# A two-adapter residual kernel on TensorE: the fourth slot's stores go to GpSimd's queue, and ScalarE's order of work is changed at both ends

## The diff under test

Three things change. From tile 15 on, GpSimd waits for each tile's copy and stores the fourth slot through its own queue, with its own semaphore; ScalarE's queue stores only the third slot, and SyncE's last waits count accordingly. From tile 15 on, ScalarE copies a finished tile to `z_tile` ahead of the high parts that it prepares for later tiles; its store is issued behind both. The second half of the trio's third group is moved out of PSUM by ScalarE and no longer by VectorE, so VectorE's first low part waits for one move fewer on its own engine, and the second half of the first tile's high part waits for ScalarE's moves.

```diff
@@ -177,6 +177,7 @@
         z_ready = sem("z_ready")
         z_copied = sem("z_copied")
         z_stored = [sem(f"z_stored{i}") for i in range(Z_RING)]
+        pool_stored = sem("pool_stored")
         ended = sem("ended")
 
         def head_f(start, width=1, rows=BATCH):
@@ -318,7 +319,10 @@
 
             def stored(last):
                 for buf in range(Z_RING):
-                    sp.wait_ge(z_stored[buf], 16 * SLOTS * ((last - buf) // Z_RING + 1))
+                    held = range(buf, last + 1, Z_RING)
+                    by_pool = sum(t + 1 >= MIN_TILES for t in held)
+                    sp.wait_ge(z_stored[buf], 16 * (SLOTS * len(held) - by_pool))
+                sp.wait_ge(pool_stored, 16 * (last + 2 - MIN_TILES))
 
             def store_from(t):
                 store(t)
@@ -415,6 +419,22 @@
                         weights_from(k + 1)
                     pool.sem_inc(ended, 1)
             weights_from(1)
+
+
+            n_tiles = total(pool, 0, MIN_TILES, MAX_TILES)
+
+            def store_fourth_from(t):
+                to = pool.value_load(out_row[0:1, SLOTS * t + SLOTS - 1:SLOTS * t + SLOTS], min_val=0,
+                                     max_val=(BATCH + ALL_SLOTS - 1) * CH)
+                pool.wait_ge(z_copied, t + 1)
+                pool.dma_start(out[bass.ds(to, CH), :],
+                               z_tile[P - CH:P, t % Z_RING, :]).then_inc(pool_stored, 16)
+                if t + 1 == MAX_TILES:
+                    return
+                with pool.If(n_tiles > t + 1):
+                    store_fourth_from(t + 1)
+                    pool.sem_inc(ended, 1)
+            store_fourth_from(MIN_TILES - 1)
             pool.sem_inc(ended, 1)
 
         @prog.scalar
@@ -470,7 +490,7 @@
             def store_rest(t, to):
 
                 act.wait_ge(z_copied, t + 1)
-                for j in range(SLOTS // 2, SLOTS):
+                for j in range(SLOTS // 2, SLOTS - 1):
                     act.dma_start(out[bass.ds(to[j], CH), :],
                                   z_tile[j * CH:(j + 1) * CH, t % Z_RING, :]).then_inc(z_stored[t % Z_RING], 16)
 
@@ -481,17 +501,25 @@
                 nc.scalar.copy(by_chunk(u_hi[:, t % U_RING, :]), u_raw[:, :, bass.ds(start, P)]
                                ).then_inc(u_hi_ready, 1)
 
-            def step(t, start, new):
+            def parts_ahead(t, start, new):
 
                 if t + 2 < MAX_TILES:
                     u_high(t + 2, start)
                 if t + 3 < MAX_TILES:
                     hi_of(t + 3, new)
+                    return numbers(ENG.Activation, t + 3)[0]
+                return None, None
+
+            def step(t, start, new):
+
+                ahead = parts_ahead(t, start, new)
                 z_out(t)
-                return numbers(ENG.Activation, t + 3)[0] if t + 3 < MAX_TILES else (None, None)
+                return ahead
 
             def step_from(t, start, new, to):
-                ahead = step(t, start, new)
+
+                z_out(t)
+                ahead = parts_ahead(t, start, new)
                 store_rest(t, to)
                 if t + 1 == MAX_TILES:
                     return
@@ -509,7 +537,7 @@
                     hi_first(made)
                     made += 1
                 if n == TO_ACT[-2]:
-                    at = fours(ENG.Activation, pos_row, SLOTS * TRIO[0], ROWS - CH, 2 * SLOTS)
+                    at = fours(ENG.Activation, pos_row, SLOTS * TRIO[0], ROWS - CH, 3 * SLOTS)
                     hi_first(2)
 
 
@@ -523,13 +551,14 @@
             act.wait_ge(dve_half_moved, 1)
             for c in range(CHUNKS // 2):
                 nc.scalar.copy(u_hi[:, 0, c * P:(c + 1) * P], u_raw[:, c, 0:P]).then_inc(u_hi_chunk, 1)
-            act.wait_ge(trio_ready, 5)
-            moved_half(nc.scalar.copy, 1, 1, at[SLOTS:]).then_inc(act_half_moved, 1)
+            for i in (1, 2):
+                act.wait_ge(trio_ready, 4 + i)
+                moved_half(nc.scalar.copy, i, 1, at[SLOTS * i:SLOTS * (i + 1)]).then_inc(act_half_moved, 1)
             hi_first(CHUNKS - 1)
             act.wait_ge(meta_ready, 1)
             (_, new), (start, following) = numbers(ENG.Activation, 0, 2)
-            act.wait_ge(act_half_moved, 3)
-            act.wait_ge(dve_half_moved, 3)
+            act.wait_ge(act_half_moved, 4)
+            act.wait_ge(dve_half_moved, 2)
             u_high(1, start)
             hi_of(1, new)
             hi_of(2, following)
@@ -693,8 +722,6 @@
             moved_half(v.tensor_copy, 2, 0, at_last).then_inc(dve_half_moved, 1)
             dve.wait_ge(trio_ready, 4)
             moved_half(v.tensor_copy, 0, 1, at_first).then_inc(dve_half_moved, 1)
-            dve.wait_ge(trio_ready, 6)
-            moved_half(v.tensor_copy, 2, 1, at_last).then_inc(dve_half_moved, 1)
             dve.wait_ge(raw_end_zeroed, 1)
             dve.wait_ge(act_moved, len(TO_ACT))
             dve.wait_ge(dve_moved, len(TO_DVE))
@@ -702,8 +729,8 @@
             dve.wait_ge(dve_half_moved, 1)
             dve.wait_ge(u_hi_chunk, CHUNKS // 2)
             low_half(0).then_inc(u_lo_half, 1)
-            dve.wait_ge(act_half_moved, 3)
-            dve.wait_ge(dve_half_moved, 3)
+            dve.wait_ge(act_half_moved, 4)
+            dve.wait_ge(dve_half_moved, 2)
             v.tensor_copy(high[:, halves(1)], raw[:, halves(1)]).then_inc(u_hi_rest, 1)
             dve.wait_ge(u_hi_rest, 1)
             low_half(1).then_inc(u_split, 1)
```

## The computation

```python
w = weight[adapter_ids]                     # 64 x 512 x 512
x = x + einsum('bsi,boi->bso', x, w)        # large, along the 512 steps
W = weights[condition]                      # 64 x 32 x 32
x = x + einsum('bct,bcd->bdt', x, W)        # small, along the 32 channels
```

## The kernel as it stood

| | before |
|---|---|
| time, median of 3 runs | 76.15 us (76.03 to 76.62) |
| time of the profiled execution | 76.5 us |
| span of the profile | 74.3 us |
| TensorE matmul busy | 68.5 us, 92% |
| ScalarE busy | 46.0 us, 62% |
| VectorE busy | 39.7 us, 53% |
| GpSimd busy | 28.5 us, 38% |
| TensorE's share of the chain that ended last | 86% |
| mean granted TensorE clock, share of full speed | 0.987 |

### Its profile

How to read it: one execution, slowest core, us unless ns; L and a number is a source line. 1 busy time by engine, 2 the same in 40 slices (tenths; PEclk the granted TensorE clock), 3 DMA queues, 4 the chain that set the end, 5 groups by cost and what they waited for, 6 DMA issues and landing times.

```text
span 74.3 us, 2178 instructions
## 1 busy us (share of the span) xinstructions
PE 68.5 (92%) x359; PEld 56.3 (76%) x359; DVE 39.7 (53%) x124; ACT 46.0 (62%) x124; POOL 28.5 (38%) x69
## 2 busy tenths in 40 slices
PE   5989999999989999999999999999999999999600
PEld 2249999999958888888888888888888888888300
DVE  3349888689896899618921330793693330300000
ACT  2955898879876994389463365975976245305320
POOL 6558878889908999970019000000000000000000
PEclk9999999999999999999999999999999999999995
DMA  0599999999999514539984444344354444522522
GB/s 0 182 292 397 391 401 358 341 380 391 408 414 417 232 45 109 124 87 204 334 287 124 102 110 111 95 108 106 84 132 106 115 106 106 142 75 74 141 64 86
DMA packets 7921, 14.46 MB, mean 195 GB/s; under 512 B 1664, under 2 KB 2240, under 8 KB 7904
## 3 DMA queue, kind: packets, MB, share of 16 engines
q1 hardware_dynamic: 7280, 12.78, 54.0%
q0 software_dynamic: 288, 1.05, 4.7%
q10 hardware_dynamic: 336, 0.46, 1.9%
HBM read 9.56 MB, written 4.72 MB: 192 GB/s over the span
## 4 chain that ended last, share of the span: by engine, by line
PE 86%; DMA 3%; issue 2%; DVE 2%; DVEq 1%; ACT 1%; ACTq 0%
PE z_ps L808 36%; PE u_ps L808 29%; PE u_ps L759 18%; DMA head_sb<-head 3%; ACT z_tile L468 1%; PE rows_ps L759 1%; PE slots_ps L759 1%; PE z_ps L759 1%; DVE u_lo L689 1%; DVEq L189 1%; ACTq L189 0%; DVE u_raw L240 0%; DVE key_own L571 0%; PE rows_ps L791 0%; DVE key_all L572 0%
## 5 line engine op out<-in xcount | busy, mean ns | idle before, releaser
L648 DVE TENSOR_TENSOR u_lo<-u_raw,u_hi 128x512 fp32r<-128x512 f32 x17 | 12.2, 724 | 17.8 <-ACT u_hi L481 17.0
L360 POOL TENSOR_TENSOR w_raw<-w_raw,eye_sb 128x128 f32<-128x128 f32 x20 | 13.2, 687 | 8.1 <-DMA w_raw<-w 7.8
L481 ACT CAST u_hi<-u_raw 128x512 fp32r x19 | 11.8, 621 | 5.5 <-PE z_ps L808 3.7
L759 PE MATMUL u_ps<-blocks,x_all 128*128 128x128 f32 x116 | 13.9, 278 | 0.2 <-DVE blocks L223 0.2
L759 PEld LDWEIGHTS u_ps<-blocks,x_all 128*128 128x128 f32 x116 | 13.3, 192 | 0.8 <-DMA x_all<-x 0.7
L808 PE MATMUL z_ps<-w_hi,u_lo 128*128 (+1 forms) x40 | 11.1, 392 | 0.2 <-DVE u_lo L689 0.2
L633 DVE TENSOR_TENSOR w_lo<-w_raw,w_hi x16 | 10.8, 736 | 0.9 <-ACT w_hi L459 0.7
L808 PE MATMUL z_ps<-w_hi,u_hi 128*128 (+1 forms) x40 | 11.1, 392 | 0.0
L808 PE MATMUL z_ps<-w_lo,u_hi 128*128 (+1 forms) x40 | 11.0, 390 | 0.0
L468 ACT COPY z_tile<-u_ps 128x512 f32<-128x512 f32 x8 | 4.7, 586 | 9.4 <-PE u_ps L808 9.4
L223 POOL TENSOR_TENSOR blocks<-tab_sb 32x32 f32<-32x32 f32 x36 | 9.1, 252 | 3.7 <-ACT tab_sb L428 1.3
(11 more groups left out here) (81 smaller groups left out, 50.2 us busy)
## 6 DMA issues: line engine op xcount, KB each, us to landing
out<-z_tile SPq DMA_DIRECT2D x66, 64.0 KB, 1.6
x_all<-x SPq DMA_DIRECT2D x14, 256.0 KB, 4.6
w_raw<-w SPq DMA_DIRECT2D x6, 512.0 KB, 7.1
w_raw<-w SPq DMA_DIRECT2D x4, 256.0 KB, 5.8
w_raw<-w POOLq DMA_DIRECT2D x2, 512.0 KB, 5.7
x_all<-x SPq DMA_DIRECT2D x4, 128.0 KB, 6.0
out<-z_tile ACTq DMA_DIRECT2D x6, 64.0 KB, 2.1
tab_sb<-tab ACTq DMA_DIRECT2D x1, 68.0 KB, 1.9
```

What stands on the lines that cost most here:

```text
L360: nc.gpsimd.tensor_tensor(at, at, ident, ALU.add).then_inc(eye_added, 1)
L481: nc.scalar.copy(by_chunk(u_hi[:, t % U_RING, :]), u_raw[:, :, bass.ds(start, P)]).then_inc(u_hi_ready, 1)
L648: v.tensor_tensor(by_chunk(u_lo[:, t % U_RING, :]), u_raw[:, :, bass.ds(start, P)], by_chunk(u_hi[:, t % U_RING, :].bitcast(F32)), ALU.sub ...
L759: last = nc.tensor.matmul(result[:, c * P:(c + 1) * P], x_all[:, n, c * P:(c + 1) * P], blocks[:, n, :])
```

## Expected

TensorE was taken to bound the kernel, leaving only the stall in front and the tail to give time. Gains of 0.15 us in front and 0.55 us in the tail take 76.15 to about 75.4 us, range 75.0 to 76.1.

## Timing with the edit

Run time went down by 0.98%.

| | before | after |
|---|---|---|
| time, median of 20 runs each | 76.47 us | 75.72 us |
| ratio to before, 95% interval | 1 | 0.9902 (0.9882 to 0.9922) |
| time of the profiled execution | 76.5 us | 75.67 us |
| span of the profile | 74.3 us | 73.6 us |
| time less span, mean over runs | 2.15 us | 1.93 us |

The change makes the kernel 1.0% faster. The traces show 0.38 us less in the large product and 0.75 us less in the tail, but the large product also begins 0.44 us later on the span's clock, 0.12 us of it because everything in the span begins that much later. Of these 0.44 us, 0.40 are there by 9 us, ahead of every instruction that the change adds or moves: the matmul that follows the first 32 of the small product starts at 9.16 us, before at 8.76. A trace is one execution; over the runs the span is 73.86 us in the mean, before 74.30.

A forecast was written before the change was run, and what follows sets the result against it.

The forecast's parts named there:

- The sum: Whole kernel: 0.15 us from the front plus 0.55 us from the tail, 0.7 us in all.
- The step on the tail: Tail: copying the last tile ahead of ScalarE's unused cast starts it at about 69.9, not 70.41 us, gaining 0.5 us.
- The size of the tail: Last landings: ScalarE's store near 73.2 us, GpSimd's near 73.1, instead of 73.7 before; about 0.55 us gained.
- The step on the front: Ahead of the first low part: without VectorE's 0.61 us move, TensorE's 0.23 us idle shrinks; counted 0.15 us, at most 0.23.
- The give-back that was expected behind the stall: Front: ScalarE's added move holds up the high part's second half and weights by up to 0.61 us, costing a little.
- The way to a slower kernel: Tail: a small store taking 4 us on GpSimd's queue would land the last slot at 74.6 us, making the time 76.9 us.

## Looking back

### Why the prediction was right in its sum, and which of its steps were not

The change has three parts: the move of half of one group of the small product's result from VectorE to ScalarE, the new order on ScalarE (copy of a finished tile ahead of casts for later ones), and the store of the fourth slot through GpSimd's queue.

**The main cause.** GpSimd's store makes the kernel faster: added to the kernel before with nothing else changed, it measured a ratio of 0.9927 (0.9897 to 0.9958), of the 0.9902 (0.9882 to 0.9922) of the whole change. All four kernels with it measured 0.9902 to 0.9948, with intervals below 1; the three without it measured 1.0022 to 1.0092. In the traces it shortens the tail, from the last matmul's end to the span's end, from 4.4 to 3.7 us. How this becomes time is shown only in part: over the runs of the kernel with the store alone the mean span fell by 0.09 us, from 74.30 to 74.21, and the time outside the span by 0.42, from 2.15 to 1.73. The rest of the gain can't be given to one of the other parts: the kernels with the store and one part more measured 0.9919 and 0.9948, and their intervals overlap with both.

**The sum.** The forecast was 0.7 us of gain, from the known median of 76.15 us to about 75.4; measured were 75.72 against 76.47, 0.75 us. That the sum fits so well is luck, in which errors cancel: too little was counted for the tail, something for the front, which gave nothing that the time shows, and nothing at all for two terms that moved as much as those counted. These are the time outside the span (0.42 us less with the store alone, 0.35 more with the move alone) and the start of the large product (0.44 us later in the trace of the whole change).

**The step on the tail: the gain of 0.5 us was put down to the new order, and GpSimd's store to little.** This is the wrong step. Before, ScalarE issued two stores for each of the last tiles (0.89 us), and its stream of cast, copy, stores and the loads behind them took 2.69 us (from a cast at 67.20 us to the next at 69.89), nearly all of a tile's 2.72, so that it came to its last cast, of a high part that no tile uses, only as the last matmul ended, 0.54 us behind the end of the second store's issue. Taking one store away lets it come a microsecond earlier: with GpSimd's store alone the cast ran before the last matmul's end and the copy started 0.03 us behind it. With GpSimd's store, undoing the order left the tail at 3.65 us, just what it is with the order. In the traces the order gains only where the second store stays: with the move and without GpSimd's store the tail is 3.9 us in the new order, against 4.4 to 4.6 in the old, and even there no gain in time was seen (ratio 1.0027, 0.9971 to 1.0083). The prediction read a late copy as the effect of the cast directly ahead of it; what made cast and copy late was the issue of the second store, one step further back.

**The size of the tail: 0.55 us were forecast, 0.75 measured.** The last landing was expected at 73.2 us, from ScalarE, whose store was to wait for the cast's end. It did not: the store was issued at 70.84 us, while the cast ran from 70.47 to 71.09, and landed near 72.6. GpSimd's store landed last, at 73.1 us, as forecast, but by luck, since the terms were others: issued 0.64 us behind the copy's end and not at once, and landing 1.9 us later and not 2.5.

**The step on the front: 0.15 us, at most 0.23.** The bound was TensorE's idle time ahead of the first matmul on a low part, which VectorE made behind the move. It was wrong in the trace, and the gain is not seen in the time. The idle time of 0.23 us in the matmul's row is counted from the modelled end of the matmul before it. Two tiles, 24 matmuls, take 5.44 us, one start every 227 ns, while a matmul's row lasts 390 ns; by starts, the stall was 0.40 us (the late pair of matmuls started 0.86 us behind the pair before it, after the change 0.46), and the large product shrank by 0.38 us in the whole change, by 0.36 with the move alone. The Trainium skill, "TensorE: Matmul & The Clock Gate", section "Step-by-step: what each phase is for", says that the drain of one matmul overlaps the fill of the next; this trace agrees, with 227 ns from start to start beside 390 ns of one. The give-back that was expected behind the stall, from ScalarE's later high part, was only some 0.02 to 0.04 us.

**Where the front's gain went.** The move alone is no faster: ratio 1.0022 (0.9991 to 1.0054). Its trace shows 0.36 us less in the large product, but over the runs its span is only 0.18 us shorter (74.12 against 74.30), and its time less its span is 0.35 us longer (2.50 against 2.15), where the profile has no records. The three kernels with the move and without GpSimd's store have 2.50 to 2.52 there, those with the store and without the move 1.73 to 1.75, those with both 1.93 to 1.96. Why the part outside depends on the program in this way is not shown. The large product also starts later, at 20.3 to 21.3 us in the single traces of the changed kernels against 20.1 before. In the whole change 0.40 of its 0.44 us, and with the store alone 1.02 of its 1.15, are there by 9.2 and 9.8 us, before any changed instruction has run. The first matmuls of the small product lasted up to 550 ns in these two traces, against up to 378 before and 275 for most of them in all three. In the four traces with GpSimd's store the matmul behind the first 32 starts at 9.08 to 9.78 us, in the four without it at 8.76 to 9.06; so the program with the store may itself begin slower, which would fit a mean span that fell so little, but with one trace of each kernel this is not shown.

**The way to a slower kernel**, a small store of 4 us on GpSimd's queue, did not come: in the whole change three such stores landed in 2.0 us (median), the last in 1.9.

### What to carry to other kernels

When an instruction on an in-order engine is late, follow its stream back a whole period: taking a DMA issue (0.45 us here) off an engine that just keeps pace moves everything behind it, and may make a reordering needless. Measure a stall of TensorE from start to start, since the idle column starts at a modelled end and showed 0.23 us for 0.40. Before a gain within the span is counted, compare the time less the span of both programs over several runs; here the move's gain of 0.36 us in the large product came with 0.35 us more outside the span. Look for the first place in two traces where they part: the late start of the large product at 20 us was nearly all there at 9, ahead of every changed instruction.

### What the runs showed of the hardware

- The time less the span is steady for one program, 2.06 to 2.22 us over 21 runs of before, and differs between programs that differ by a few instructions: 1.73 us with GpSimd's store alone, 2.50 with the move alone.
- GpSimd began a store 0.64 us after the copy that it waited for, 0.49 us of it with nothing in the profile to wait for; ScalarE issued its store 0.27 us behind the same copy's end, while a cast was running.
- With GpSimd's store at the end of the program, all records in the span begin about 0.12 us later, as the first matmul at 1.03 us instead of 0.92.
- In the trace with GpSimd's store alone the first matmuls of the small product lasted up to 550 ns and reached 275 by 7.5 us; in that of before their mean was 278 ns from 5.5 us on. With a first start that is 0.27 us later, this makes 1.02 of the 1.15 us by which the large product starts later there.
- Two stores of 64 KB issued one behind the other on ScalarE's queue took 2.1 to 2.2 us for the second; where ScalarE had only one, it took 1.7 to 1.8.
